# Swapping the two waits in front of the score products of an attention kernel

## What was changed

The two waits in front of a step's first score product change their order in the program. Both stay, with the same semaphores and values.

```diff
                     if t == 0 or group_of[t - 1] != g:
                         pe.wait_ge(slots[g % 2].loaded, 16 * Operands.LOADS * (g // 2 + 1))
+                    if t >= 1:
+                        pe.wait_ge(exp_a_done, t)
                     if t >= 2:
                         pe.wait_ge(exp_b_done, t - 1)
-                    if t >= 1:
-                        pe.wait_ge(exp_a_done, t)
                     for c, kt, at, w, column in steps[t]:
```

## The program it belongs to

```python
Q = jnp.concatenate([Qc, Qr], axis=-1)
K = jnp.concatenate([Kc, Kr], axis=-1)
scores = jnp.einsum('bhqd,bhkd->bhqk', Q, K)
scores = jnp.clip(scores, -80.0, 80.0)
causal = jnp.tril(jnp.ones((S, S), dtype=bool))
scores = jnp.where(causal, scores, -jnp.inf)
weights = jax.nn.softmax(scores / jnp.sqrt(jnp.float32(d_qk)), axis=-1)
attn = jnp.einsum('bhqk,bhkd->bhqd', weights, V)
```

## The kernel as it stood

| | us |
|---|---|
| median of 3 runs | 2111.18 (2110.66 to 2111.86) |
| profiled execution, its own time | 2109.88 |
| span of its profile | 2107.9 |
| TensorE busy (multiplies) | 1970.0 (93%) |
| ScalarE busy | 1628.8 (77%) |
| VectorE busy | 1608.8 (76%) |
| large exponential, line L1683, 544 times | 857.4, 1576 ns each |
| small exponential, line L1682, 544 times | 388.7, 715 ns each |
| first weight load of a head's product into `ps_a`, L1775, 2688 times | 206.1, 92 ns each |

### Its profile

One profiled execution on the slowest core, in us unless ns is written; L12 is line 12 of the kernel. 1 busy time (PEld: TensorE's weight loads), 2 busy tenths in 40 slices (PEclk: granted clock), 3 DMA queues, 4 the chain that ended last, 5 costly groups with the idle time before them and its releaser, 6 DMA issues. The chain is left out here.

```text
span 2107.9 us, 54312 instructions
## 1 busy us (share of the span) xinstructions
PE 1970.0 (93%) x23334; PEld 998.0 (47%) x23334; DVE 1608.8 (76%) x2223; ACT 1628.8 (77%) x1945; POOL 576.9 (27%) x416
## 2 busy tenths in 40 slices
PE   5999999999999589999899999999999999999986
PEld 2655665565565255555433444333443333343335
DVE  7867766766764777877688888888888888888877
ACT  5545644544554677787799999999999999999972
POOL 1643554454455365666200000000000000000008
PEclk9999999999999799999999999999999999999999
DMA  3000010010011255556522222222221222221229
GB/s 104 21 21 21 21 41 21 21 41 21 21 55 37 99 180 168 189 174 136 194 66 73 70 68 59 67 70 68 72 72 55 68 69 52 61 61 45 67 86 322
DMA packets 130222, 166.29 MB, mean 79 GB/s; under 512 B 13632, under 2 KB 101696, under 8 KB 129728
## 3 DMA queue, kind: packets, MB, share of 16 engines
q1 hardware_dynamic: 127952, 160.59, 25.8%
q10 hardware_dynamic: 2032, 2.24, 0.3%
HBM read 91.21 MB, written 71.57 MB: 77 GB/s over the span
## 5 line engine op out<-in xcount | busy, mean ns | idle before, releaser
L1683 ACT ACTIVATE c_probs<-c_ps_b 128x1536 f32<-128x1536 f32 x544 | 857.4, 1576 | 0.0
L1795 PE MATMUL c_ps_o<-c_probs,c_v 128*32 128x256 f32 (+3 forms) x6656 | 582.5, 453 | 3.8 <-DVE c_probs L1715 0.8
L1715 DVE TENSOR_SCALAR c_probs<-c_probs 128x2048 f32<-128x2048 f32 (+2 forms) x415 | 434.1, 1056 | 69.8 <-ACT c_probs L1683 67.9
L1775 PE MATMUL c_ps_a<-c_qk 24*128 24x256 f16 (+2 forms) x2688 | 444.5, 291 | 21.9 <-ACT c_probs L1682 16.6
L1775 PE MATMUL c_ps_b<-c_qk 24*128 24x256 f16 (+2 forms) x8064 | 453.4, 294 | 0.0
L1682 ACT ACTIVATE c_probs<-c_ps_a 128x512 f32<-128x512 f32 x544 | 388.7, 715 | 3.4 <-PE c_ps_b L1775 1.8
L1775 PEld LDWEIGHTS c_ps_a<-c_qk 24*128 24x128 f16 x2688 | 206.1, 92 | 369.7 <-ACT c_probs L1683 188.3
L1942 POOL TENSOR_TENSOR d_prod<-d_prod,d_x 128x1024 f32<-128x1024 f32 x8 | 26.2, 3290 | 1025.5 <-DVE d_prod L1930 1025.5
L1795 PEld LDWEIGHTS c_ps_o<-c_probs,c_v 128*32 128x32 f32 x6656 | 161.7, 108 | 245.8 <-issue 126.6
L258 POOL TENSOR_TENSOR a_hidh<-a_hid,a_hidh 128x512 f16<-128x512 f32 x128 | 170.2, 1348 | 233.6 <-ACT a_hidh L356 229.8
L1775 PEld LDWEIGHTS c_ps_b<-c_qk 24*128 24x128 f16 x8064 | 212.3, 93 | 0.8 <-issue 0.2
(11 more groups left out here) (250 smaller groups left out, 2855.7 us busy)
## 6 DMA issues: line engine op xcount, KB each, us to landing
v_d<-b_val SPq DMA_DIRECT2D x16, 1024.0 KB
c_v<-v_d SPq DMA_DIRECT2D x64, 256.0 KB
rows<-in_x SPq DMA_DIRECT2D x16, 512.0 KB, 4.8
x_d<-rows_out SPq DMA_DIRECT2D x16, 512.0 KB, 3.2
rows<-x_d SPq DMA_DIRECT2D x16, 512.0 KB, 5.0
qc_d<-b_qc SPq DMA_DIRECT2D x16, 512.0 KB
kc_d<-b_kc SPq DMA_DIRECT2D x16, 512.0 KB
gate_d<-rows_out SPq DMA_DIRECT2D x16, 512.0 KB, 3.3
```

Source lines behind the costliest of these rows:

```text
L1683: nc.scalar.activation(probs[:, t % NPROB, PARTS[1]], ps_b[:, t % 2], ACT.Exp, scale=unscale).then_inc(exp_b_done, 1)
L1715: nc.vector.tensor_scalar(tile, tile, P_MAX, P_MIN, ALU.min, ALU.max).then_inc(clip_done, 1)
L1775: mm = nc.tensor.matmul(into, k[rows, hk, kt * P:(kt + 1) * P], tokens[rows, hq], start=(i == 0), stop=(i == len(TERMS) - 1), tile_positio ...
L1795: mm = nc.tensor.matmul(ps_o[j * VW:(j + 1) * VW, column:column + w], v[:, kt, j * VW:(j + 1) * VW], probs[:, step % NPROB, j, at:at + w], ...
```

## A guess before measuring

ScalarE was taken to bound the attention at 1.835 us a step, hiding the added 0.06 us except at perhaps ten chunk ends: 2111.2 + 0.6 = 2111.8 us, no change, between 2109 and 2116.

## On the chip

About level: a run takes 0.18% less time than it did.

| | before | after |
|---|---|---|
| median, us | 2111.18 (21 runs, 2110.09 to 2112.53) | 2107.51 (21 runs, 2106.76 to 2109.07) |
| ratio after / before | | 0.9982, 95% interval 0.9976 to 0.9988 |
| span of the profile, us | 2107.9 | 2106.1 |
| small exponential, mean ns | 715 | 766 |
| large exponential, mean ns | 1576 | 1627 |

The kernel became faster by 3.7 us. From the start of the first exponential of the attention to the end of the last (1030.77 to 2035.72 us before, 1032.26 to 2033.48 after), the two profiles show 1004.95 and 1001.22 us, also a difference of 3.7 us. The spans of these two executions differ by only 1.8 us, because the part ahead of the attention, which the change leaves alone, happened to take 1.5 us longer in the second and the part behind it 0.4.

The account below looks back on a forecast made before the run.

Parts of the forecast that it names:

- What bounds the stage: Attention stage: ScalarE, busy 199.68 of 200 us, sets the pace at 1.835 us a step, with nothing idle left.
- Which wait moves where: Before a step's scores: weight load waits for the large exponential, multiply for the small one; the change exchanges these.
- What the move costs: From small exponential to the next: at most 0.06 us added, hidden in nearly every step by 0.2 us free.
- before it hardly goes earlier: Weight load before the change: small exponential ended at 1116.10, load began at 1116.22, multiply at 1116.25, despite TensorE idle 0.43 us.
- the rest of the load: Weight load ahead of the scores: its remainder, at most 0.09 - 0.03 = 0.06 us, can be added.
- Where it shows: Only at chunk ends where the stream restarts without slack: 64 at most, perhaps ten exposed, 0.6 us in sum.
- the gain from an earlier start: Scores starting earlier gain nothing: ScalarE's idle time is 0.32 of 200 us, under 2 us in the stage.
- perhaps ten steps without slack: Of at most 64 chunk ends, perhaps ten truly exposed, each 0.06 us slower, 0.6 us together.

## Afterwards

### Why the prediction was wrong in direction and size

The kernel became faster by 3.7 us, from 2111.18 to 2107.51 (ratio 0.9982, 0.9976 to 0.9988); forecast was 2111.8 us, in a range from 2109 to 2116. The main cause, shown by experiment: with the wait for the small exponential on the weight load instead of the multiply, a step's scores start 0.09 us sooner after that exponential, and the 32 of 544 steps in which TensorE is slower than ScalarE are shorter by that much, 32 x 0.094 = 3.0 us. Of the other 0.7 us, 0.6 lies in two single steps of the trace before, and its cause is not shown.

- **What bounds the stage: right for all but these 32 steps.** ScalarE was taken as the bound of the attention, 1.835 us a step. In the other 511 steps the ends of the small exponential stay 1.82 to 1.85 us apart, but for 7 steps before and 4 after. With the waits exchanged in every step but those 32 the kernel took 2110.15 us against 2111.32 (ratio 0.9994, 0.9985 to 1.0003).

- **Which wait moves where: right.** It was read that the first wait in the program goes to the weight load and the last to the multiply, and that the change exchanges the two. The releaser in front of the load changed from the large exponential to the small one.

- **What the move costs: wrong, and in sign.** The step that failed was: the load can now start only once the small exponential is done, so up to 0.06 us is added between that exponential and the multiply. In place of it, the lag from the small exponential's end to the first multiply fell from 0.15 to 0.06 us. The warning stood in a row that the prediction quoted: TensorE idle for 0.43 us, the load's own wait long met, and yet the load began 0.12 us after the small exponential, 0.03 ahead of the multiply. It was read as "before it hardly goes earlier", and from that only the rest of the load was counted as a cost. The row said more: a wait on the multiply held the load back as well. The load itself began later that way (0.12 us behind the exponential) than with the wait on it (0.05). With a long-met wait for other data on the load, the wait for the large exponential gone, and the small one's still on the multiply, the kernel took 2112.07 us (ratio 1.0004, 0.9995 to 1.0013) with a lag of 0.14 to 0.15; so it is the place of this wait that counts, not which other wait leaves the load.

- The Trainium skill, "TensorE: Matmul & The Clock Gate" (Part 2, Step-by-step), says that the engine's queue pulls weight loads ahead of multiplies in flight where their row groups do not conflict or the load goes to a background buffer. Where multiplies run, the trace agrees: after the change the load of a step's second product begins at 1117.43, 0.01 us behind the start of the first multiply, which takes 0.28. One might take from that rule that a load whose own wait is met is done long before the multiply behind it is released. No row here shows that for a multiply that waits: with ScalarE's two exponentials in the other order TensorE sat idle for 1.13 us in front of the multiply, and the load still began only 0.03 us before it. The measurement decides.

- **Where it shows: the steps were found in kind, but mis-sized, and the gain from an earlier start was ruled out.** The prediction allowed for perhaps ten steps without slack, at 0.06 us each, and said that an earlier start would gain nothing, since ScalarE was idle for only 0.32 of 200 us. But all 32 long steps, at the seams of two chunks, use up their slack and more. There the values of three pieces hold TensorE for 2.19 us from one step's scores to the next, 0.36 more than ScalarE's step. Scores that start 0.09 us sooner come with 0.09 us more in hand: the small exponential ahead of a long step is 0.90 us long instead of 0.81, against 0.60 without slack. So the lost time of the long step that was looked at falls from 2.00 - 1.835 = 0.165 us to 1.91 - 1.835 = 0.075; the mean over all 32 falls from 0.153 to 0.060. With the exchange in these 32 steps alone the kernel took 2108.33 us against 2111.32 (ratio 0.9986, 0.9977 to 0.9995), which is 3.0 of the 3.7 us.

- **Why the busy time hid it.** In such a step before, the large exponential's record ends at 1117.63 + 1.66 = 1119.29 and the next small one begins at 1119.34: 0.05 us of idle time. From end to end of the small exponentials the step is 0.165 us too long. The records of one ScalarE instruction and the next overlap elsewhere by up to 0.3 us, so the overlap has to be used up before idle time shows. The 0.32 us in 200 us read as the most that could be won was about a third of what was lost there: 200 us hold 109 steps, 6.4 of them long, and 6.4 x 0.153 = 0.98 us.

- **The price by itself.** With the small exponential last in every step, where nothing covers the lag, the kernel took 2749.27 us with the old order of the waits and 2693.56 with the new one, 55.7 us less; in the traces 45 us are 0.083 us in every step, and the rest lies in longer steps, 40 of them with the old order of the waits and 32 with the new, nearly all of which (40 and 29) touch stretches at the lower granted clock.

What is left open: why the load starts late when the multiply behind it waits. The 0.09 us that the exchange gives back is as long as one weight load's record (0.09 us), but no run changed the length of a load alone, so this is a likeness and not a cause shown.

### What to carry to other kernels

Where several waits stand in front of a matmul, let the weight load carry the one that is met last; in this kernel that was the one that stands first in the program. Here the multiply then started 0.05 to 0.06 us behind the exponential instead of 0.15. Look for the steps in which the feeding engine is slower than the bounding one, and ask how far ahead it enters them; a saving that is hidden in all other steps is worth its full length there. To find lost time on an engine whose records overlap, take the distances between the ends of like instructions, not its idle time.

### What the runs showed of the hardware

A wait on a multiply also holds back the weight load in front of it, though the load's own wait is met: the load began 0.12 us and the multiply 0.15 behind the event, against 0.05 and 0.05 to 0.06 with the wait on the load.

TensorE's clock was lower in the kernels with more idle time on it. The mean granted clock of an execution was 0.985 to 0.987 before, where TensorE is busy for 93% of the span, and 0.966 to 0.968 with the small exponential last and the old order of the waits, where it is busy for 74%. The granted clock (the third number from the right) of three stretches of that kernel, the first in ordinary steps, the second ahead of a longer one, the third in it:

```profile
1529.00:1531.00 2.00, 0.89 (x16) 0.27 (x9) 0.27 (x2) 1.88 (x2) 0.00 (x0) 1.00 0.00 0
1532.00:1533.90 1.90, 0.42 (x8) 0.00 (x0) 1.41 (x2) 1.83 (x2) 0.00 (x0) 0.72 0.20 69
1534.40:1538.00 3.60, 3.60 (x28) 0.73 (x20) 2.08 (x4) 1.94 (x2) 0.00 (x0) 0.50 0.02 5
```

What TensorE did there, in the timeline of the same kernel:

```profile
1531.78 0.64 PE L1795 MATMUL c_ps_o<-c_probs,c_v 128*32 128x256 f32 x8
...
1533.98 0.58 PE L1775 MATMUL c_ps_a<-c_qk 24*128 24x512 f16 x1 [1.56 <-ACT c_probs L1683]
...
1535.38 2.79 PE L1795 MATMUL c_ps_o<-c_probs,c_v 128*32 128x512 f32 x16
```

The values of half a step ended at 1531.78 + 0.64 = 1532.42, and TensorE was then idle for 1.56 us, where an ordinary step of this kernel shows 1.13. The clock fell within this idle time: a mean of 0.72 over 1.90 us is 1.06 us at 0.5 and the rest at 1.0, if it fell once, so it fell at about 1532.84, 0.4 us behind these values. What in the work ahead of that brought it down, no run here shows. The scores and the values behind ran at 1.2 instead of 2.4 GHz: the values with three pieces took 2.79 us, where the changed kernel shows 1.50 for them. The two steps here took 3.60 and 4.12 us, where ordinary ones take 2.96.
